# A cross network on one core: three of seven float32 products of a chunk as float32r matmuls on halves

### What is the reference?

```python
B, F0, D = 512, 39, 16             # M = 128
x0 = xk = e                        # gathered embeddings, (B, F0, D)
for W in (f0, f1, f2):             # (39*39, 128), (128*39, 128), (128*39, 128)
    z = einsum('bfd,bgd->bfgd', x0, xk).reshape(b, f * g, d)
    xk = einsum('bpd,pm->bmd', z, W)
    outs.append(xk)
z = sum(concatenate(outs, axis=1), axis=-1)
h = concatenate([z, dense_ctx], axis=1)
h = maximum(h @ W_top1 + b_top1, 0)
h = maximum(h @ W_top2 + b_top2, 0)
y = h @ W_top3
```

### What was edited?

The products 4, 5 and 6 of each chunk from the third chunk on are split into a high part (float32r, ScalarE) and a low part (VectorE), with their weights split once, and weighed in three float32r matmuls. The tables move. To make room, x0's buffers move into w2's, W2 is loaded after the last use of x0, and the top layers' weights lie elsewhere.

```diff
-PAIRS_AT = {(0, 3): 0, (0, 5): 1, (0, 8): 2, (1, 1): 3, (1, 5): 4, (1, 7): 5, (1, 9): 6}
-WEIGH_AT = {(0, 7): 0, (0, 9): 1, (1, 2): 2, (1, 5): 3, (1, 9): 4, (2, 2): 5, (2, 5): 6}
+PAIRS_AT = {(0, 3): 0, (0, 5): 1, (0, 8): 2, (1, 1): 3, (1, 7): 4, (1, 9): 5, (2, 1): 6}
+HIGH_AT = {(2, 0): [4, 5], (2, 2): [6]}
+LOW_AT = {(2, 1): 4, (2, 3): 5, (2, 8): 6}
+WEIGH_AT = {(0, 7): 0, (0, 9): 1, (1, 2): 2, (1, 5): 3, (2, 3): 4, (2, 5): 5, (2, 9): 6}
+SPLIT = 4
...
-        x0c = sb("x0c", [F, CHUNK])
-        spread = sb("spread", [ZMAX, CHUNK])
-        rot = sb("rot", [128, ZT, CHUNK])
+        dense = sb("dense", [128, CHUNK])
+        wt2 = sb("wt2", [128, H1 // 128, H2])
+        pair_halves = sb("pair_halves", [128, 2, 2, CHUNK], f32r)
+        w0_halves = sb("w0_halves", [ZMAX, 2, (ZT - SPLIT) * M], f32r)
...
+        x0_flat = w2[:, :, :].rearrange("p f m -> p (f m)")
+        rot = x0_flat[:, 0:ZT * CHUNK].rearrange("p (z c) -> p z c", z=ZT)
+        spread = x0_flat[0:ZMAX, ZT * CHUNK:(ZT + 1) * CHUNK]
+        x0c = x0_flat[0:F, (ZT + 1) * CHUNK:(ZT + 2) * CHUNK]
...
-        wt1 = rot[:, 0:4, :]
-        dense = rot[:, 4, :]
+        wt1 = pairs[:, 0:4, :]
...
             load_x0(1, before=0)
-            sp.dma_start(w2[:, :, :].rearrange("p f m -> p (f m)"), args["w2"]).then_inc(w2_in, 16)
             with sp.Fori(1, NCH - 1) as c:
...
             sp.wait_ge(pairs_used, NCH * ZT)
+            sp.wait_ge(x0c_in, NCH * 16)
+            sp.wait_ge(spread_in, NCH * 16)
+            sp.wait_ge(xt_done, NCH)
+            sp.dma_start(w2[:, :, :].rearrange("p f m -> p (f m)"), args["w2"]).then_inc(w2_in, 16)
             w_top1 = args["W_top1"]
             sp.dma_start(wt1[:, 0:3, :], w_top1[0:3 * M, :].rearrange("(k p) n -> p k n", p=128)).then_inc(mlp_in, 16)
-            sp.wait_ge(pad_clear, 1)
+            sp.wait_ge(pad_clear, 2)
...
+            def pair_high(c, z):
+                act.wait_ge(pairs_ready, c * ZT + z + 1)
+                if z < SPLIT + 2:
+                    act.wait_ge(pairs_used, c * ZT)
+                else:
+                    act.wait_ge(pairs_used, c * ZT + z - 1)
+                nc.scalar.copy(ph[(z - SPLIT) % 2][0:ZMAX, :], pairs[0:ZMAX, z % NZ, :]).then_inc(ph_ready, 1)
...
+            def pair_low(c, z):
+                dve.wait_ge(ph_ready, (c - 2) * (ZT - SPLIT) + (z - SPLIT + 1))
+                nc.vector.tensor_tensor(pl[(z - SPLIT) % 2][0:ZMAX, :], pairs[0:ZMAX, z % NZ, :],
+                                        ph[(z - SPLIT) % 2][0:ZMAX, :].bitcast(fp32), ALU.subtract).then_inc(pl_ready, 1)
...
                     if last and k == 0:
                         dve.wait_ge(pairs_ready, NCH * ZT)
-                        nc.vector.memset(rot[:, 3:5, :], 0.0).then_inc(pad_clear, 1)
+                        nc.vector.memset(dense[:, :], 0.0).then_inc(pad_clear, 1)
+                        dve.wait_ge(pairs_used, NCH * ZT)
+                        nc.vector.memset(wt1[:, 3, :], 0.0).then_inc(pad_clear, 1)
...
                         if (k, g) in pairs_at and not last:
                             form_pairs(c + 1, pairs_at[k, g])
+                        if (k, g) in LOW_AT and not first and not last:
+                            pair_low(c + 1, LOW_AT[k, g])
...
+            def weigh_halves(c, z):
+                pe.wait_ge(pl_ready, (c - 2) * (ZT - SPLIT) + (z - SPLIT + 1))
+                i = z - SPLIT
+                high, low = w0h[:, i * M:(i + 1) * M], w0l[:, i * M:(i + 1) * M]
+                nc.tensor.matmul(X1[:, :], high, ph[i % 2][0:ZMAX, :], start=False, stop=False)
+                nc.tensor.matmul(X1[:, :], low, ph[i % 2][0:ZMAX, :], start=False, stop=False)
+                nc.tensor.matmul(X1[:, :], high, pl[i % 2][0:ZMAX, :], start=False,
+                                 stop=(z == ZT - 1)).then_inc(pairs_used, 1)
...
-                            weigh_pairs(c + 1, weigh_at[k, g])
+                            if weigh_at[k, g] < SPLIT or first:
+                                weigh_pairs(c + 1, weigh_at[k, g])
+                            else:
+                                weigh_halves(c + 1, weigh_at[k, g])
```

More of the change, by code:

```diff
@@ L160, in tower_kernel @@
         head = sum2[0:F, 0:TILE]
-        wt1 = rot[:, 0:4, :]
-        dense = rot[:, 4, :]
+        wt1 = pairs[:, 0:4, :]
         h1 = [prod[:, m % 2, m // 2, :] for m in range(H1 // 128)]
-        wt2 = pairs[:, 0:2, :].rearrange("p a (k n) -> p (a k) n", n=H2)
-        h2 = [pairs[:, 2 + m, :] for m in range(H2 // 128)]
+        h2 = [prod[:, m, 2, :] for m in range(H2 // 128)]
         out2 = sum4
+        ph, pl = ([pair_halves[:, part, i, :] for i in range(2)] for part in range(2))
+        w0h, w0l = w0_halves[:, 0, :], w0_halves[:, 1, :]
+        w0s = w0[:, SPLIT:ZT, :].rearrange("p z m -> p (z m)")
         gh = [w1h[:, i * B:(i + 1) * B] for i in range(ROUND)]
@@ L226, in tower_kernel @@
         pairs_used = sem("pairs_used")
+        ph_ready = sem("ph_ready")
+        pl_ready = sem("pl_ready")
+        w0h_ready = sem("w0h_ready")
+        w0l_ready = sem("w0l_ready")
         xt_done = sem("xt_done")
@@ L359, in _ @@
             sp.wait_ge(pairs_used, NCH * ZT)
+            sp.wait_ge(x0c_in, NCH * 16)
+            sp.wait_ge(spread_in, NCH * 16)
+            sp.wait_ge(xt_done, NCH)
+            sp.dma_start(w2[:, :, :].rearrange("p f m -> p (f m)"), args["w2"]).then_inc(w2_in, 16)
             w_top1 = args["W_top1"]
             sp.dma_start(wt1[:, 0:3, :], w_top1[0:3 * M, :].rearrange("(k p) n -> p k n", p=128)).then_inc(mlp_in, 16)
-            sp.wait_ge(pad_clear, 1)
+            sp.wait_ge(pad_clear, 2)
             sp.dma_start(wt1[0:KD, 3, :], w_top1[3 * M:3 * M + KD, :]).then_inc(mlp_in, 16)
             sp.dma_start(dense[0:KD, :], args["dense"]).then_inc(mlp_in, 16)
-            sp.dma_start(wt2, args["W_top2"].rearrange("(k p) n -> p k n", p=128)).then_inc(mlp_in, 16)
+            sp.dma_start(wt2[:, :, :], args["W_top2"].rearrange("(k p) n -> p k n", p=128)).then_inc(mlp_in, 16)
             sp.wait_ge(y_ready, 1)
@@ L536, in body @@
                             keep_spread(c + 1)
+                        if (k, a) in HIGH_AT and not first and not last:
+                            for z in HIGH_AT[k, a]:
+                                pair_high(c + 1, z)
+                        if first and (k, a) == (1, 0):
+                            act.wait_ge(w0_ready, 1)
+                            nc.scalar.copy(w0h, w0s).then_inc(w0h_ready, 1)
                         if a == 1 and k == 0 and not first:
@@ L682, in body @@
                             form_pairs(c + 1, pairs_at[k, g])
+                        if (k, g) in LOW_AT and not first and not last:
+                            pair_low(c + 1, LOW_AT[k, g])
+                        if first and (k, g) == (1, 3):
+                            dve.wait_ge(w0h_ready, 1)
+                            nc.vector.tensor_tensor(w0l, w0s, w0h.bitcast(fp32), ALU.subtract).then_inc(w0l_ready, 1)
                         if (k, g) == (TPC - 1, 3) and not last:
@@ L810, in first_layer @@
             def first_layer(part, m):
-                src, kt = [(out0[:, :], 0), (dense, 3), (G[:, F, :], 1), (out2[:, :], 2)][part]
+                src, kt = [(out0[:, :], 0), (dense[:, :], 3), (G[:, F, :], 1), (out2[:, :], 2)][part]
                 return nc.tensor.matmul(H1P[m][:, :], wt1[:, kt, m * 128:(m + 1) * 128], src,
```

### Where does the old version spend its time?

How to read it: one execution, slowest core, us unless ns; L and a number is a source line. 1 busy time by engine, 2 the same in 40 slices (tenths; PEclk the granted TensorE clock), 3 DMA queues, 4 the chain that set the end, 5 groups by cost and what they waited for, 6 DMA issues and landing times.

```text
span 657.0 us, 13103 instructions
## 1 busy us (share of the span) xinstructions
PE 637.8 (97%) x2571; PEld 473.5 (72%) x2571; DVE 529.9 (81%) x1683; ACT 428.4 (65%) x1356; POOL 484.6 (74%) x502
## 2 busy tenths in 40 slices
PE   5889999999999999999999999999999999999998
PEld 5656777787777777777778777777777777776673
DVE  3866979888787879797988878787979798876892
ACT  2734667776666767666777666676766677774871
POOL 6786687978788888888797888878888874656000
PEclk8879999999999999999999999999999999999999
DMA  6453404030211304040404022130404040100000
GB/s 205 135 169 148 131 5 142 3 127 18 87 58 41 104 12 133 12 133 3 142 3 128 17 73 73 43 102 12 133 7 138 3 141 0 56 30 0 1 0 0
DMA packets 32588, 45.44 MB, mean 69 GB/s; under 512 B 7444, under 2 KB 15688, under 8 KB 32318
## 3 DMA queue, kind: packets, MB, share of 16 engines
q1 hardware_dynamic: 27422, 43.97, 20.8%
q0 software_dynamic: 5152, 1.32, 2.1%
HBM read 42.68 MB, written 2.58 MB: 69 GB/s over the span
## 4 chain that ended last, share of the span: by engine, by line
PE 91%; DVE 3%; POOL 2%; DMA 1%; issue 1%; SPq 1%; ACT 1%; ACTq 0%; DVEq 0%
PE Y L834 22%; PE Y L835 21%; PE Y L836 21%; PE X L774 14%; PE MISC L795 5%; POOL emb L387 2%; PE Y L813 1%; PE Y L943 1%; PE Y L926 1%; PE MISC L784 1%; PE Y L928 1%; PE Y L927 1%; DVE accd L675 1%; DVE w1l L749 1%; DVE pairs L631 1%
## 5 line engine op out<-in xcount | busy, mean ns | idle before, releaser
L675 DVE SCALAR_TENSOR_TENSOR accd<-Y,x0t,accd 128x128 f32<-128x128 f32 x1216 | 334.9, 342 | 56.4 <-PE Y L836 54.9
L531 ACT ACTIVATE prod<-Y,x0t 128x128 f32<-128x128 f32 x1024 | 290.8, 376 | 63.5 <-PE Y L836 60.8
L834 PE MATMUL Y<-w1h,x1h 128*128 128x512 f32 (+1 forms) x640 | 297.8, 465 | 1.3 <-DVE x1l L711 1.3
L835 PE MATMUL Y<-w1l,x1h 128*128 128x512 f32 (+1 forms) x640 | 248.9, 389 | 0.0
L836 PE MATMUL Y<-w1h,x1l 128*128 128x512 f32 (+1 forms) x640 | 247.3, 386 | 0.0
L381 POOL DMA_INDIRECT emb<-in_tables,rows_now x140 | 134.1, 958 | 34.4 <-issue 22.5
L834 PEld LDWEIGHTS Y<-w1h,x1h 128*128 128x128 f32 x640 | 121.1, 189 | 47.8 <-DVE accd L675 10.9
L835 PEld LDWEIGHTS Y<-w1l,x1h 128*128 128x128 f32 x640 | 121.4, 190 | 43.5 <-issue 19.2
L836 PEld LDWEIGHTS Y<-w1h,x1l 128*128 128x128 f32 x640 | 121.2, 189 | 24.1
L774 PE MATMUL X<-pairs,w 126*128 126x512 f32 (+1 forms) x224 | 113.3, 589 | 4.7 <-DVE pairs L631 4.7
L416 POOL TENSOR_TENSOR sum<-sum,accd 128x512 f32<-128x512 f32 x64 | 83.0, 1296 | 30.1 <-DVE accd L675 29.2
(11 more groups left out here) (106 smaller groups left out, 330.4 us busy)
## 6 DMA issues: line engine op xcount, KB each, us to landing
rot<-x_scratch SPq DMA_DIRECT2D x105, 252.0 KB
spread<-x_scratch SPq DMA_DIRECT2D x15, 252.0 KB
w<-in_w SPq DMA_DIRECT2D x1, 2496.0 KB, 11.2
emb<-in_tables,rows_now POOLq DMA_INDIRECT x140
x_scratch<-emb SPq DMA_DIRECT2D x42, 50.0 KB
rot<-x_scratch SPq DMA_DIRECT2D x7, 189.0 KB
x0c<-x_scratch SPq DMA_DIRECT2D x15, 78.0 KB
G<-in_w SPq DMA_DIRECT2D x1, 1024.0 KB, 5.0
```

Source lines behind the costliest of these rows:

```text
L531: done = nc.scalar.activation(prod[:, par, a, i * M:(i + 1) * M], Y[(k * NG + g) % NY][:, i * M:(i + 1) * M], ACT.Copy, scale=x0t[:, k, f: ...
L675: nc.vector.scalar_tensor_tensor(out=acc, in0=src, scalar=x0t[:, k, f:f + 1], in1=other, op0=ALU.mult, op1=ALU.add).then_inc(acc_step, 1)
L834: nc.tensor.matmul(out_y, x1h[:, here], w1h[:, cols], start=True, stop=False)
L835: nc.tensor.matmul(out_y, x1h[:, here], w1l[:, cols], start=False, stop=False)
```

### How fast was the old version?

| | |
|---|---|
| time, median of 3 runs | 657.19 us (657.11 to 658.05) |
| profiled execution | 658.8 us, span 657.0 us, granted TensorE clock 0.987 |
| TensorE matmul busy | 637.8 us, 97% |
| VectorE busy | 529.9 us, 81% |
| ScalarE busy | 428.4 us, 65% |
| GpSimd busy | 484.6 us, 74% |
| the chain that ended last | TensorE 91%, of it the Y matmuls 64% and the X products 14% of the span; VectorE 3% |

### What happened to the run time?

The kernel now needs 11.7% more time.

The changed kernel takes 734.49 us (median of 4 runs, 731.8 to 738.6) against 657.62 us (657.11 to 658.96): ratio 1.117, 95% interval 1.114 to 1.120. It is slower by 77 us, beyond the upper end of the range, 722 us. The profiled execution took 738.6 us, the longest of its runs, with a span of 736.8 us and a granted TensorE clock of 0.958 (0.987 before). Over the four runs the time falls as the granted clock rises: 738.6 us at 0.958, 736.9 at 0.961, 732.1 at 0.970, 731.8 at 0.972.

The account below looks back on a forecast made before the run. The prediction took TensorE to bound the chunk loop: stalls of 2.5 and 1.9 us less a 0.5 us gain made 3.9 us per chunk, 55 us in 14 chunks. It forecast 712 us, range 696 to 722, slower with chance 0.93.

Parts of the forecast that it names:

- TensorE bounds the loop, and a stall is lost: Chunk loop: TensorE's matmuls follow without a gap and VectorE waits for it, so a TensorE stall is lost time.
- The stalls, 2.5 us ahead of product 4 and 1.9 us ahead of product 6, none ahead of product 5: TensorE in each chunk: waits for low parts late in VectorE's queue, 2.5 us and 1.9 us; product 5 without stall.
- ScalarE's copies: ScalarE in the chunk loop: its copies were expected off the path, with no time added.
- The gain, 0.51 us per chunk from three shorter products: Products 4 to 6: a 0.86 us float32 matmul becomes three float32r at 0.23 us, saving 0.17 us each.
- The strongest way to the other side: VectorE finishes low parts before TensorE asks, so only shorter matmuls count: 14 times 0.51 us, 650 us; faster had chance 0.05.
- Nothing added for loading W2 late: Kernel's end: W2 (11.2 us) runs ahead of top layers' weights, 16.5 us before their first use; nothing added, 2 us at most.
- The sum is 2.5 + 1.9 - 0.5 = 3.9 us per chunk: Chunk loop: two TensorE waits less the gain from shorter matmuls, 3.9 us per chunk, 55 us in 14 chunks.

### Why was the prediction wrong?

The prediction was slower, 712 us, 3.9 us for each of 14 chunks. The measured time is 734.5 us. The direction holds, and so do the two waits that the loss was added up from; one term is missing. The main cause of the loss: TensorE, which bounds the kernel, waits twice per chunk for low parts that stand late in VectorE's queue (57.4 us of waits in the trace), and behind the first of the two it mostly runs at its lower clock level. When useless matmuls filled that wait, so that as much time was lost in it but the clock stayed up, the kernel was 16.5 us faster by medians, and still 60.5 us slower than before; with the same work at other places in the queues it was 2 us faster than before. Point by point:

- **TensorE bounds the loop, and a stall is lost.** Right. With the same tables, buffers and late W2 but float32 products the kernel took 659.63 us, ratio 1.0018 (0.9998 to 1.0039); with the split at its places 734.49 us.
- **The stalls, 2.5 us ahead of product 4 and 1.9 us ahead of product 6, none ahead of product 5.** Right: by starts 2.50 and 1.91 us in the chunk read, and product 5 follows the matmul ahead of it without a wait. ScalarE's copies were expected off the path, and they were: the copy for product 4 ended at 335.27, and VectorE came to its subtraction at 336.95.
- **The gain, 0.51 us per chunk from three shorter products.** Right as to the matmuls: with the same work at other places in the queues, where TensorE waits for a low part once instead of 28 times, most chunks take about 35.03 us instead of 35.58, 0.55 less. A float32 product of 0.86 us is 3.7 times a float32r matmul of 0.23 us. The Trainium skill, in "FP8 and Floating Point Precision" (section "TensorE Precision Notes"), says that true float32 takes four passes through the array; the trace agrees with that as closely as 3.7 does.
- **The strongest way to the other side: the low parts are ready in time, and the kernel takes 650 us.** It did not come about with the tables as they were. With better places the kernel took 655.47 us, 0.9967 (0.9955 to 0.9978) of the time before, so even then about 5 us of the 7 were lost again; in the profiled execution they lie in five longer chunks of the 14.
- **Nothing added for loading W2 late.** Right: from the last transposes of x0 to the end 92.92 us after, 92.56 us before.
- **The step that failed: "The sum is 2.5 + 1.9 - 0.5 = 3.9 us per chunk".** This adds the two waits, less the gain, and lacks a term, the slower clock behind a wait: 1.5 us per chunk (41.43 us in the changed kernel, 39.95 with the clock kept up). It priced every matmul behind the stalls at 0.23 us, the spacing before the change; but the idle time itself changed it. Behind the first stall, the granted clock was 0.57 over 3.61 us, and matmuls of 512 columns started 0.43 us apart. Nine useless matmuls in the stall kept the clock at 1.00 there: from product 4 to product 5 it took 2.18 us instead of 3.61, and the kernel 717.98 us instead of 734.49. The changed kernel's own trace shows the same without any filling: in the one of its 14 chunks in which the clock stayed at 1.00, with the same wait, the chunk took 39.69 us, and its neighbours 41.07 and 41.23 at 0.96. The Trainium skill, "TensorE: Matmul & The Clock Gate" (section "What's actually happening"), says that the clock is at one of two levels, 1.2 or 2.4 GHz, set by how busy TensorE has been; the trace agrees: 512 columns in 0.43 us are the lower level, in 0.23 us about the upper.
- **The rest.** With the wait filled, the loss is 60.5 us where 55 were forecast: 39.95 us per chunk against 35.58, so 4.4 instead of 3.9. Most chunks of that kernel take about 39.69 us, 4.11 over 35.58, and that adds up to within 0.01 us: waits of 2.53 and 1.90 us, 0.11 us behind each for the first float32r matmul, whose successor starts 0.34 us later and not 0.23, less the gain of 0.55. The other 0.26 us comes from two longer chunks, 40.20 and 42.57 us; in the longest the clock fell behind the wait ahead of product 6.

### What carries over to other kernels?

A cheaper instruction on the bounding engine pays only if its operands stand early enough in the other engines' queues: add up those queues, in order, from a common start, and compare with the bounding engine's own way there. When the sum shows a stall on TensorE that the trace before did not have, price the matmuls behind it at the lower clock level too (here 0.43 us instead of 0.23 for 512 columns), as one case of the range. Before a split is given up for its cost, move its parts in the queues: here the same work at other places went from 734.5 to 655.5 us, against 657.5 without the split.

### What did the runs show of the hardware that was not expected?

- Filling TensorE's idle time ahead of product 4 with nine useless matmuls per chunk made the changed kernel 16.5 us faster (734.49 to 717.98 us): idle time of TensorE cost more than its own length.
- Behind like stalls the clock did not always fall. In the changed kernel, the wait ahead of product 4 is shown as 2.35 us in two successive chunks with different ends: in one, 2.18 us pass from product 4 to product 5 at clock 1.00; in the next, the stretch takes 3.36 us (starts 296.73 and 300.09). In the 14 chunks of the profiled execution that stretch took 2.18 us once and 2.77 to 4.01 us in the others. A clock of 1.00 in the next stretch of work stood behind a wait of 1.74 us ahead of product 6; in the kernel with the filled wait, a wait shown as 1.81 us at the same place once had 0.53 over 3.62 us behind it. What decides it, these runs do not show.

In the changed kernel (the clock stands behind POOL): the chunk in which the clock stayed up, the short stretch in it, the stretch behind the wait of 1.74 us, and then the two waits of 2.35 us:

```profile
228.91:268.60 39.69, 35.60 (x151) 27.22 (x150) 32.29 (x106) 26.19 (x87) 30.60 (x31) 1.00 0.18 53
...
257.08:259.26 2.18, 2.18 (x9) 1.80 (x10) 1.61 (x5) 0.48 (x2) 1.96 (x3) 1.00 0.00 0
...
346.92:348.48 1.56, 1.56 (x6) 1.23 (x7) 0.72 (x3) 0.48 (x1) 0.68 (x1) 1.00 0.00 0
```

```profile
257.08 0.50 PE L826 MATMUL X<-pair_halves,w_halves 126*128 126x512 f32 x1 [2.35 <-DVE pair_halves L668]
...
296.73 0.50 PE L826 MATMUL X<-pair_halves,w_halves 126*128 126x512 f32 x1 [2.35 <-DVE pair_halves L668]
...
300.09 0.63 PE L826 MATMUL X<-pair_halves,w_halves 126*128 126x512 f32 x1
```
